# A two-layer graph network: base products handed over by single PSUM banks, and dense half blocks spread over all edges of layer two

## What was changed

In both layers a base product is handed over by one PSUM bank (one chunk of the pair) where two banks were handed over before, and PE finishes the first chunk's three matmuls before it begins the second's. In layer one's pairs that run with a dense half block, DVE weights all four products of the second half, ACT makes no share of it, and PE transposes `msg` alone. In layer two 12 dense turns run ahead where 10 did, and the other 12 run with every second of 96 pairs where 14 ran with each of 56.

```diff
-DFIRST = (4, 10)
+DFIRST = (4, 12)
 MIXED = tuple(DTURNS - d for d in DFIRST)
+SPAN = (4, 8)
+MIXP = tuple(n * m for n, m in zip(SPAN, MIXED))
+ONE = MIXP[0]
...
+        def dense_of(l, q, n):
+
+            every = SPAN[l] // 4
+            return (q + DFIRST[l], n // every) if n % every == 0 else None
...
-            def messages(s, k, half):
-                wait(dve, based, k * 2 + (1 + half))
+            def messages(s, k, half, two):
                 if half == 0:
                     wait(dve, coef_set, k + 1)
                     wait(dve, msg_t, k - 1)
-                wait(dve, shared, k * 2 + (half + 1))
-                for b in range(half * NB // 2, (half + 1) * NB // 2 - 1):
+                given = half == 0 or two
+                last = (half + 1) * NB // 2 - 1 - given
+                for b in range(half * NB // 2, last + 1):
...
+                        if b % (NB // 2) == 0:
+                            if half == 0:
+                                wait(dve, shared[0], k * 2 + (j + 1))
+                            elif two:
+                                wait(dve, shared[1], k * 2 + (j + 1 - 2 * ONE))
+                            else:
+                                wait(dve, based, k * 4 + (3 + j))
...
-                        i.then_inc(linked, 2 if b % (NB // 2) == NB // 2 - 2 else 1)
+                        i.then_inc(linked, 3 if given and b == last and j == 0 else 1)
...
-                    if b_:
+                    if b_ and two:
                         make_shares((u + 1) % 2, k - 1, 1)
...
-                    wait(pe, linked, k * 16 - (8 if half == 0 else 0))
-                    wait(pe, shared, k * 2 + (half - 1))
...
                     for j in range(2):
-                        nc.tensor.matmul(o[j], gT_hi[:, s, j, :], hi, start=True, stop=False)
-                        nc.tensor.matmul(o[j], gT_hi[:, s, j, :], lo, start=False, stop=False)
-                    wait(pe, gt_rest, k + 1)
-                    for j in range(2):
-                        i = nc.tensor.matmul(o[j], gT_lo[:, s, j, :], hi, start=False, stop=True)
-                    i.then_inc(based, 1)
+                        o = ps_b[half][:, j, :, :].rearrange("p b d -> p (b d)")
+                        wait(pe, linked, k * 16 + (half * 8 + j - 9))
+                        nc.tensor.matmul(o, gT_hi[:, s, j, :], hi, start=True, stop=False)
+                        nc.tensor.matmul(o, gT_hi[:, s, j, :], lo, start=False, stop=False)
+                        if j == 0:
+                            wait(pe, gt_rest, k + 1)
+                        nc.tensor.matmul(o, gT_lo[:, s, j, :], hi, start=False, stop=True).then_inc(based, 1)
...
-                            nc.tensor.matmul(ps_m[:, j, :], msg[:, s, j, :], ident[:, :], start=True, stop=False)
-                            i = nc.tensor.matmul(ps_m[:, j, :], share[:, s, 1, j, :], ident[:, :],
-                                                 start=False, stop=True)
+                            if two:
+                                nc.tensor.matmul(ps_m[:, j, :], msg[:, s, j, :], ident[:, :], start=True, stop=False)
+                                i = nc.tensor.matmul(ps_m[:, j, :], share[:, s, 1, j, :], ident[:, :],
+                                                     start=False, stop=True)
+                            else:
+                                i = nc.tensor.transpose(ps_m[:, j, :], msg[:, s, j, :], ident[:, :])
...
-                    for i in range(4):
-                        step_m(q * 2 + i // 2, i % 2, True, not first or i > 0, not first or i > 1, not first,
-                               (q + DFIRST[l], i))
+                    for n in range(SPAN[l]):
+                        step_m(q * (SPAN[l] // 2) + n // 2, n % 2, True, not first or n > 0, not first or n > 1,
+                               not first or n > 3, dense_of(l, q, n), l > 0)
```

More of the change, by code:

```diff
@@ L215, in build_rgcn @@
         gt_rest = sem("gt_rest")
-        shared = sem("shared")
+        shared = [sem(f"shared{h}") for h in range(2)]
         based = sem("based")
@@ L603, in split_basis @@
                 if l:
-                    dve.wait_ge(based, 2 * PAIRS)
+                    dve.wait_ge(based, 4 * PAIRS)
                 nc.vector.tensor_tensor(basis_lo[:, :], basis_raw.rearrange("p b d -> p (b d)"),
@@ L648, in split_rows @@
                 wait(dve, gt_moved, k + 1)
-                wait(dve, based, k * 2 - 2)
+                wait(dve, based, k * 4 - 4)
                 nc.vector.tensor_tensor(gT_lo[:, s, :, :], gT[:, s, :, :], gT_hi[:, s, :, :].bitcast(F32),
                                         ALU.subtract).then_inc(gt_rest, 1)
-            def messages(s, k, half):
-                wait(dve, based, k * 2 + (1 + half))
+            def messages(s, k, half, two):
                 if half == 0:
@@ L666, in messages @@
                         sofar = share[:, s, 0, j, :] if b == 0 else o
+                        if b % (NB // 2) == 0:
[5 more added lines that the diff above has]
+                                wait(dve, based, k * 4 + (3 + j))
                         if b > 0:
-                            before = 6 + 2 * j if b == NB // 2 else 2 * b + j - 1
+                            before = 7 + j if b == NB // 2 else 2 * b + j - 1
                             dve.wait_ge(linked, k * 16 + before)
@@ L739, in dense_half, with step_m @@
                         move_y(t * 4 + (H + i - 1), j // 2, j % 2 * Q)
-                def step_m(it, u, a_, m_, c_, dense=None, l=l, K=K):
+                def step_m(it, u, a_, m_, c_, dense=None, two=True, l=l, K=K):
                     if m_:
-                        messages((u + 1) % 2, it * G + (K + u - 1), 0)
+                        messages((u + 1) % 2, it * G + (K + u - 1), 0, two)
                     if a_:
@@ L749, in step_m @@
                     if m_:
-                        messages((u + 1) % 2, it * G + (K + u - 1), 1)
+                        messages((u + 1) % 2, it * G + (K + u - 1), 1, two)
                     if c_:
@@ L763, in mixed @@
                 def mixed(q, first=False):
-                    for i in range(4):
-                        step_m(q * 2 + i // 2, i % 2, True, not first or i > 0, not first or i > 1,
-                               (q + DFIRST[l], i) if l else None)
+                    for n in range(SPAN[l]):
+                        step_m(q * (SPAN[l] // 2) + n // 2, n % 2, True, not first or n > 0, not first or n > 1,
+                               dense_of(l, q, n) if l else None, l > 0)
                 mixed(0, True)
@@ L770, in _ @@
                     dve.wait_ge(same_in[1], 2 * 16)
-                with dve.Fori(1, 5) as q:
-                    mixed(q)
-                if l == 0:
+                    with dve.Fori(1, 5) as q:
+                        mixed(q)
                     dve.wait_ge(same_in[2], 3 * 16)
-                with dve.Fori(5, MIXED[l]) as q:
+                with dve.Fori(1 if l else 5, MIXED[l]) as q:
                     mixed(q)
@@ L782, in _ @@
                     move_y(h + 1, 0, Q, TAILQ - Q, TAIL)
-                with dve.Fori(2 * MIXED[l], TURNS) as it:
-                    for u in range(G):
-                        step_m(it, u, True, True, True)
+                for u in range(G):
+                    step_m(MIXP[l] // 2, u, True, True, True, None, l > 0 or u > 0)
+                if MIXP[l] // 2 + 1 < TURNS:
+                    with dve.Fori(MIXP[l] // 2 + 1, TURNS) as it:
+                        for u in range(G):
+                            step_m(it, u, True, True, True)
                 step_m(TURNS, 0, False, True, True)
@@ L900, in dense_half, with step_m @@
                         move_y(h - 1, j // 2, j % 2 * Q)
-                def step_m(q, i, next_, a_, d_, dense=None, b_=True, l=l, K=K, H=H):
+                def step_m(q, i, next_, a_, d_, dense=None, b_=True, two=True, l=l, K=K, H=H):
                     u = i % 2
@@ L913, in step_m @@
                             wait(act, run_t, k - (LAG - 1))
-                        wait(act, based, k * 2 - 2)
+                        wait(act, based, k * 4 - 4)
                         wait(act, gt_rest, k - 1)
@@ L930, in make_shares @@
                 def make_shares(s, k, half):
-                    wait(act, based, k * 2 + (1 + half))
                     if half == 0:
@@ L937, in make_shares @@
                     for j in range(2):
-                        i = nc.scalar.activation(share[:, s, half, j, :], ps_b[half][:, j, NB // 2 - 1, :], ACT.Copy,
-                                                 scale=coef_now[:, s, j * NB + b:j * NB + b + 1])
-                    i.then_inc(shared, 1)
+                        wait(act, based, k * 4 + (2 * half + j + 1))
+                        nc.scalar.activation(share[:, s, half, j, :], ps_b[half][:, j, NB // 2 - 1, :], ACT.Copy,
```

(41 more changed lines are left out.)

## What the kernel has to compute

```python
def _rgcn_layer(h, src, dst, rel, basis, w_comp, loop_w, bias):
    W = jnp.einsum('rb,bio->rio', w_comp, basis)
    seg = dst.astype(jnp.int32) * N_REL + rel.astype(jnp.int32)
    agg = jax.ops.segment_sum(h[src], seg, num_segments=N_ENT * N_REL)
    agg = agg.reshape(N_ENT, N_REL, -1)
    msg = jnp.einsum('nri,rio->no', agg, W)
    out = msg + h @ loop_w + bias
    return jax.nn.relu(out)
...
h = _rgcn_layer(entity_emb, ...)   # basis1, w_comp1, loop_w1, bias1
h = _rgcn_layer(h, ...)            # basis2, w_comp2, loop_w2, bias2
...
x = _layernorm(x + h, axis=-1)
```

## The kernel as it stood

| | before |
|---|---|
| median time | 1368.21 us |
| profiled execution | 1370.17 us, span 1368.4 us |
| PE busy | 1112.7 us (81%) |
| DVE busy | 1079.1 us (79%) |
| POOL busy | 1006.3 us (74%) |
| ACT busy | 840.2 us (61%) |
| DMA traffic | 242.16 MB, mean 177 GB/s |
| granted PE clock, mean | 0.918 |

### Its profile

How to read it: one execution, slowest core, us unless ns; L and a number is a source line. 1 busy time by engine, 2 the same in 40 slices (tenths; PEclk the granted TensorE clock), 3 DMA queues, 4 the chain that set the end, 5 groups by cost and what they waited for, 6 DMA issues and landing times.

```text
span 1368.4 us, 33598 instructions
## 1 busy us (share of the span) xinstructions
PE 1112.7 (81%) x7262; PEld 982.4 (72%) x7262; DVE 1079.1 (79%) x3661; ACT 840.2 (61%) x2494; POOL 1006.3 (74%) x801
## 2 busy tenths in 40 slices
PE   3789999999999999977799999999999999300000
PEld 3778988988988988866689889898888888200000
DVE  3657777777777769943388888888799999996886
ACT  1356666666666665533366666666566666596888
POOL 5877777788888888887777777788888888886000
PEclk9899999999999999989999999999999999655555
DMA  6885544466666663569854444466663447799996
GB/s 162 278 269 191 171 146 156 142 137 134 126 128 140 128 124 35 83 136 275 284 183 153 146 154 147 142 129 139 121 153 35 54 54 192 199 351 360 423 421 278
DMA packets 123759, 242.16 MB, mean 177 GB/s; under 512 B 18610, under 2 KB 76592, under 8 KB 123056
## 3 DMA queue, kind: packets, MB, share of 16 engines
q1 hardware_dynamic: 48368, 180.69, 35.7%
q0 software_dynamic: 69856, 57.85, 28.9%
q10 hardware_dynamic: 5488, 3.15, 0.8%
HBM read 137.06 MB, written 104.56 MB: 177 GB/s over the span
## 4 chain that ended last, share of the span: by engine, by line
PE 56%; DMA 16%; POOL 15%; issue 6%; ACT 2%; SPq 2%; DVE 2%; POOLq 0%; ACTq 0%; DVEq 0%
POOL nodes L495 15%; PE ps_y L1045 10%; PE ps_b L1142 9%; PE ps_b L1143 9%; PE ps_b L1146 9%; DMA nodes<-store,put_i 6%; PE ps_x L1034 5%; PE ps_m L1180 4%; PE ps_m L1179 4%; DMA store<-nodes 4%; DMA xin<-nodes 3%; PE ps_g L1163 2%; PE ps_g L1168 2%; ACT store L1011 2%; DMA out_rows<-store 1%
## 5 line engine op out<-in xcount | busy, mean ns | idle before, releaser
L495 POOL DMA_INDIRECT nodes<-store,put_i x392 | 617.8, 1576 | 119.4 <-issue 99.3
L670 DVE SCALAR_TENSOR_TENSOR msg<-ps_b,coef_now,msg 128x128 f32<-128x128 f32 x1960 | 541.1, 343 | 126.7 <-ACT share L938 121.9
L938 ACT ACTIVATE share<-ps_b,coef_now 128x128 f32<-128x128 f32 x784 | 245.5, 364 | 366.9 <-PE ps_b L1146 358.8
L1142 PE MATMUL ps_b<-basis_hi,gT_hi 128*128 128x512 f32 x784 | 341.7, 436 | 2.1 <-ACT gT_hi L861 2.1
L1143 PE MATMUL ps_b<-basis_lo,gT_hi 128*128 128x512 f32 x784 | 308.2, 393 | 0.0
L522 POOL DMA_INDIRECT store<-in_x,src_i x196 | 195.8, 999 | 66.8 <-issue 59.4
L1146 PE MATMUL ps_b<-basis_hi,gT_lo 128*128 128x512 f32 x784 | 243.1, 391 | 0.0
L522 POOL DMA_INDIRECT store<-nodes,src_i x196 | 187.7, 957 | 63.1 <-issue 63.1
L1045 PE MATMUL ps_y<-loop_w,xT 128*128 128x128 f32 x1560 | 216.3, 283 | 12.1 <-DVE yout L727 9.0
L1045 PEld LDWEIGHTS ps_y<-loop_w,xT 128*128 128x128 f32 x1560 | 196.7, 198 | 19.7 <-issue 17.0
L1146 PEld LDWEIGHTS ps_b<-basis_hi,gT_lo 128*128 128x128 f32 x784 | 147.6, 188 | 33.4
(11 more groups left out here) (96 smaller groups left out, 1256.8 us busy)
## 6 DMA issues: line engine op xcount, KB each, us to landing
nodes<-yout SPq DMA_DIRECT2D x96, 512.0 KB
store<-in_x SPq DMA_DIRECT2D x39, 640.0 KB, 17.0
store<-nodes SPq DMA_DIRECT2D x39, 640.0 KB, 16.9
out_rows<-store SPq DMA_DIRECT2D x39, 640.0 KB, 17.3
xin<-nodes SPq DMA_DIRECT2D x48, 512.0 KB
xin<-in_x SPq DMA_DIRECT2D x47, 512.0 KB
nodes<-store,put_i POOLq DMA_INDIRECT x392, 3.4
store<-same_d POOLq DMA_DIRECT2D x5, 1152.0 KB, 8.2
```

What stands on the lines that cost most here:

```text
L495: pool.indirect_dma_start(out=nodes[l][:, :], out_offset=bass.IndirectOffsetOnAxis(ap=put_i[:, c:c + 1], axis=0), in_=sums[:, c, :], in_of ...
L670: i = nc.vector.scalar_tensor_tensor(out=o, in0=y, scalar=cf, in1=sofar, op0=ALU.mult, op1=ALU.add)
L938: i = nc.scalar.activation(share[:, s, half, j, :], ps_b[half][:, j, NB // 2 - 1, :], ACT.Copy, scale=coef_now[:, s, j * NB + b:j * NB + b ...
L1142: nc.tensor.matmul(o[j], gT_hi[:, s, j, :], hi, start=True, stop=False)
```

## A guess before measuring

The path runs through both layers in turn: about 18 us gained at the gate, given back by leading turns, 8 to 10 gained in layer two's pairs, taken back by late loads, ending 4 us later less 1: 1371 us, range 1356 to 1386.

## Timing with the edit

The edit cost 0.6% of the run time.

The changed kernel takes 1376.02 us (median of five runs, 1375.72 to 1377.57) against 1368.21 us: a ratio of 1.006, 95% interval 1.0045 to 1.0074. It is 0.6% slower. TensorE has less to do (1063.5 us busy against 1112.7), VectorE more (1116.9 against 1079.1), and the end still comes 5.5 us later in the profiled executions.

A forecast was written before the change was run, and what follows sets the result against it.

The forecast's parts named there:

- Layer one: Layer one's pairs with a dense half block: about 5.4 us falls to 4.8 to 5.0, 80 pairs finishing 30 to 40 us earlier.
- The gate: Border of the layers: `basis_room` stays near 574 us, PE starts layer two near 582 instead of 600, about 18 us gained.
- The leading turns: Start of layer two: twelve leading dense turns, two more, about 8.5 us each, give 18 us back; pairs start near 685.
- The pairs of layer two: Layer two: 96 pairs at a mean near 4.8 us, some 470 us with the last two against 480, 8 to 10 gained.
- The late final loads: Final stage's loads behind layer two's last dense store: they begin near 1157 us, first result near 1192 instead of 1188.
- The final stage: After the first result the rest follows at the same rate: 4 us later, less 1 for fewer scatters beside it.

## Looking back

### Why the prediction was right or wrong

The main cause of the measured outcome is layer two's new dense schedule. With that schedule alone put back the kernel took 1338.04 us, against 1368.21 for the kernel before and 1376.02 for the changed one: the rest of the change gains about 30 us and the schedule costs 38. Its 38 us are, by the marks in the two traces, 16.6 us for two more turns of dense work ahead of the pairs, 12.9 us in the pairs (21.8 us that a standstill of VectorE costs, less 8.9 us that the spread gains), and 9.7 us in which VectorE waits for the final stage's first rows, less 1.0 us in the final stage.

I forecast 1371 us in a range of 1356 to 1386, slower slightly more likely than faster. The time is in the range and the direction is right, and the argument that carried it held: a large gain in layer one that the border of the layers and SyncE's order of issue take back. Several steps came out otherwise and partly cancelled: 16 us more than I counted came over the border of the layers, and some 13 us more went into layer two's pairs. That the total still came within 5 us of the forecast is luck in that part.

- **Layer one.** I expected pairs at 4.8 to 5.0 us and a gain of 30 to 40 us. The pairs ran at 4.76 us and layer one ended 55 us earlier. With ScalarE's shares and TensorE's sums put back in layer one's pairs the distance was 5.42 us again, and layer one ended 50 us later, so about 50 of the 55 us come from TensorE's fewer passes; the eight single products on VectorE fit under them.
- **The gate.** SyncE loads layer two's first block only behind POOL's signal `basis_room`. I put that signal at 574 us, the time of the scatter that it stands ahead of in POOL's program, and TensorE's start at 582 in place of 600. The step that failed is dating the signal by that scatter: the signal was given at 552.9 us and TensorE started at 559.5, where it had started at 593.5 before. The trace of the kernel before had the signal at 551.3 us and that scatter at 574.0. The gate still cost 21 us of waiting, but 34 us reached layer two and not 18.
- **The leading turns.** I counted 8.5 us for each. Twelve took 111.4 us, 9.3 each; the ten before had taken 92.5. So the pairs started 15 us earlier than before, where I expected no gain.
- **The pairs of layer two.** I forecast a mean of 4.8 us and 470 us in all, 8 to 10 us less than the 480 that I counted for before. They took 494.7 us, and 490.7 before, so 4 us more. What I had not seen is VectorE's jump back over a loop body that the eight-pair turn had doubled: it stands still for 2.9 to 3.2 us at each of ten returns. With 16 instructions taken out of that body of 300, and nothing else of the loop changed, the standstill was gone and the kernel took 1359.87 us; with the loop written out it took 1359.57 us and the pairs 472.9 us. The queue that loads instructions moved 87 packets in the changed kernel and 38 in the one with the shorter body. So the mean of 4.8 was right for the engines' work, and the missing term was the fetch of the instructions.
- **The late final loads.** I expected SyncE to issue them near 1157 us and the first result near 1192; they were issued from 1151.4 us and the first result came at 1187.3. This mechanism was right. With those loads issued between the dense blocks the kernel took 1363.16 us, 12.9 us less.
- **The final stage.** The step "the rest follows at the same rate, less 1 us" was mis-sized. From the first result to the end it took 186.6 us, where it had been 180.2. Results left at one in 4 us until 1219 us, and until 1228 us before; after that they go at the pace of the DMA. The smaller stock of loaded blocks is the likely reason, argued from these rows and from the 184.3 us that it took with the early loads. An earlier start lengthens the stage as well: with layer two's schedule put back, and its loads early, it took 187.9 us from a first result at 1147.7 us. The two were not taken apart further.

With both removed, the standstill and the late loads, the kernel took 1346.35 us. The two costs add (16.5 and 12.9 us alone, 29.7 together), and what then remains above 1338 us is the two more turns (15.6 us) less the 8.8 us that the spread really gains in the pairs, and 1.7 us in the final stage.

One rival falls by the traces alone. The chain of waits of the changed kernel follows POOL's scatters from 1154 to 1242 us, as if they set the end. But the last scatter starts at 1256.0 us in the kernel before, at 1262.9 in the changed one and at 1258.0 in the kernel with layer two's schedule put back, which ends 38 us ahead of the changed one. The scatters had slack.

What stays open: whether the standstill comes from the length of the body alone or also from its place in the program. The shorter body began three instructions earlier as well, because the same edit shortened code ahead of it.

### What to carry to other kernels

Before a loop body is made longer, look at what its return costs: idle time of one engine that the profile calls "issue", at the same place in every turn, with more packets on the instruction queue, was here the loop's instructions being fetched again, and 16 register operations less or a written-out loop took it away. When work of one stage is spread further along, ask which engine's program order it stands in: here the spread dense stores pushed the next stage's loads behind them. And follow a gain from border to border with marks in both traces: of layer one's 55 us none reached the end. Of the steps that took some, the standstill and the late loads could each be undone alone, the two more turns went with the schedule, and the 21 us at the gate were not undone.

### What the hardware showed that I had not expected

- In this program a loop on VectorE of 300 instructions cost 2.9 to 3.2 us at each return, and one of 284 nothing visible. TensorE's loop over the same eight pairs shows no such gap.
- POOL's signal came ahead of where its neighbours stand in the trace. In program order it follows the wait for scatter 150 of layer one and stands just ahead of scatter 164. In the trace after, scatter 150 starts at 549.5 us and scatter 164 at 576.3 us; the signal's own record is at 552.9 us, about when scatter 150 lands (3.6 us after its issue, as the table of DMA issues has it). So POOL's program ran 12 scatters, 23 us, ahead of the spans that the trace shows for its DMAs. How far it can run ahead was not tested.
- A sum of two 128x128 f32 products in `ps_m` takes four passes (instructions in TensorE's trace) for each chunk and a transposition takes one. Six passes less per pair gave 0.66 us, 0.11 us each.
